# A first-layer output bank released at the residual addition, new slot tables, and identity products ahead of three TensorE jobs

**Profile.** The page is one execution under the profiler, slowest core; times in us unless marked ns, Lnnn a source line. Parts: engine busy times, 40 slices in busy tenths (PEclk is TensorE's granted clock), DMA queues, the critical chain, the costliest instruction groups (busy, mean ns, idle before and its releaser), DMA issues.

```text
span 397.0 us, 9145 instructions; the slowest of 8 cores (394.8 to 397.0 us)
## 1 busy us (share of the span) xinstructions
PE 378.5 (95%) x3172; PEld 318.0 (80%) x3172; DVE 262.4 (66%) x1029; ACT 229.9 (58%) x762; POOL 241.1 (61%) x221
## 2 busy tenths in 40 slices
PE   7799999799998998999999999989999999999996
PEld 6456796588887987798898889877879998888885
DVE  4887638798989788746444645676783699971202
ACT  2687619999888968659526648657674441111100
POOL 2496965889765638878415437787778755950000
PEclk9999988999999999999999999999999999999999
DMA  7814364132501001543301001130411133400002
GB/s 212 245 30 105 109 142 124 55 105 64 152 2 54 2 2 54 157 137 107 107 0 55 2 2 54 54 107 2 82 54 54 54 107 106 140 21 1 0 9 98
DMA packets 9661, 29.51 MB, mean 74 GB/s; under 512 B 1168, under 2 KB 1552, under 8 KB 9616
## 3 DMA queue, kind: packets, MB, share of 16 engines
q1 hardware_dynamic: 9472, 28.91, 25.0%
q10 hardware_dynamic: 144, 0.02, 0.0%
HBM read 27.87 MB, written 1.05 MB: 73 GB/s over the span
## 4 chain that ended last, share of the span: by engine, by line
PE 80%; DVE 6%; POOL 6%; issue 4%; ACT 3%; DVEq 0%; ACTq 0%; POOLq 0%
PE t_mm L72 15%; PE t_mm L74 14%; PE t_mm L73 14%; PE t_mm L856 9%; PE t_sc L846 4%; PE t_o L866 4%; POOL t_probs L1333 3%; PE t_sc L72 3%; PE t_sc L74 3%; PE t_sc L73 3%; PE t_o L900 3%; POOL w_lo L165 3%; ACT t_probs L1033 2%; PE t_mm L780 2%; DVE t_masked L1176 1%
## 5 line engine op out<-in xcount | busy, mean ns | idle before, releaser
L1333 POOL TENSOR_TENSOR t_probs<-t_probs,t_recip 128x512 f32<-128x512 f32 x96 | 103.2, 1079 | 63.0 <-DVE t_recip L1183 62.5
L165 POOL TENSOR_TENSOR w_lo<-stage,w_hi 128x512 fp32r<-128x512 f32 x74 | 100.6, 1379 | 23.9 <-DVE w_hi L158 17.4
L1033 ACT ACTIVATE t_probs<-t_masked,t_neg_max 128x128 f32<-128x128 f32 (+1 forms) x256 | 106.1, 419 | 6.8 <-DVE t_neg_max L1176 4.4
L1176 DVE CUSTOM_DVE_ANT_0 t_masked<-t_sc,mask 128x128 f32<-128x128 f32 (+1 forms) x256 | 67.3, 318 | 7.8 <-issue 7.7
L72 PE MATMUL t_mm<-turned_hi,w_hi 128*128 128x256 f32 x240 | 71.1, 296 | 1.4 <-DVE turned_lo L1122 1.4
L74 PE MATMUL t_mm<-turned_hi,w_lo 128*128 128x256 f32 x240 | 68.1, 284 | 0.0
L73 PE MATMUL t_mm<-turned_lo,w_hi 128*128 128x256 f32 x240 | 68.0, 284 | 0.0
L856 PE MATMUL t_mm<-identity,t_probs 128*128 128x128 f32 x384 | 58.4, 279 | 6.2 <-POOL t_probs L1333 4.9
L856 PEld LDWEIGHTS t_mm<-identity,t_probs 128*128 128x128 f32 x384 | 43.5, 141 | 19.5 <-POOL t_probs L1333 10.4
L1017 ACT ACTIVATE t_probsT<-t_mm 128x512 f32<-128x512 f32 x62 | 36.8, 594 | 33.0 <-PE t_mm L856 32.0
L1033 ACT ACTIVATION_READ_ACCUMULATOR t_probs<-t_masked,t_neg_max 128x1 f32 x256 | 48.8, 191 | 0.0
(11 more groups left out here) (168 smaller groups left out, 785.4 us busy)
## 6 DMA issues: line engine op xcount, KB each, us to landing
stage<-in_weights SPq DMA_DIRECT2D x37, 512.0 KB, 3.7
stage<-in_ctxT SPq DMA_DIRECT2D x4, 512.0 KB, 4.0
t_rows<-in_rows SPq DMA_DIRECT2D x2, 768.0 KB, 5.9
l_c_sb<-in_ctx SPq DMA_DIRECT2D x4, 256.0 KB, 6.6
x_cur<-in_x SPq DMA_DIRECT2D x4, 256.0 KB, 7.0
t_r<-in_ctx SPq DMA_DIRECT2D x2, 512.0 KB, 6.6
out<-t_probsT SPq DMA_DIRECT2D x3, 256.0 KB, 2.1
t_r<-in_rows SPq DMA_DIRECT2D x1, 512.0 KB, 7.7
```

Of the source, the lines that this page charges most:

```text
L165: pool.tensor_tensor(lo, source(self.stage(n)), as_f32(hi), ALU.subtract).then_inc(self.lo_done, 1)
L1033: last = act.activation(probs[:, t % RING, cols], masked[:, t % RING, cols], ACT.Exp, scale=-1.0, bias=neg_max[:, t % RING, n:n + 1], accu ...
L1176: last = dve.tensor_tensor_reduce(out=masked[:, t % RING, cols], in0=sc[t % TOGETHER][:, cols], in1=mask, scale=-1.0, scalar=-MASKED, op0= ...
L1333: pool.tensor_tensor(p, p, recip[:, t % RING, 0:H].unsqueeze(2).to_broadcast([P, H, BANK // H]), ALU.mult).then_inc(scaled, 1)
```

**Old kernel.**

| what | value |
| --- | --- |
| time, median of 3 runs | 397.48 us (lowest 397.43) |
| the profiled execution's own time | 398.9 us |
| its span, slowest of 8 cores (core 3) | 397.0 us (cores: 394.8 to 397.0) |
| TensorE (PE) matmul busy | 378.5 us, 95% of the span, 3172 instructions |
| VectorE (DVE) busy | 262.4 us, 66% |
| ScalarE (ACT) busy | 229.9 us, 58% |
| GpSimd (POOL) busy | 241.1 us, 61% |
| DMA | 29.51 MB, mean 74 GB/s |
| PE busy from 0 to 20 us, and from 380 to 397 us | 15.33 us of 20, 13.68 us of 17 |

**Task.**

```python
# L0, "columns": 1x1 convolutions over the 128 rows, softmax over 512 columns
A = softmax(einsum('bct,bcs->bts', Wn @ inorm(x) + bn, Wm @ inorm(ctx) + bm))
x = Wo @ einsum('bcs,bts->bct', Wl @ ctx + bl, A) + bo + x
# L1, grouped queries: 32 heads of 16, 8 key/value heads, then a layer norm
q, k, v = x @ Wq + bq, ctx @ Wk + bk, ctx @ Wv + bv
x = layernorm(softmax(q @ k.T / 4 + mask1) @ v @ Wo + bo + x) * gamma + beta
# L2: 16 heads of 32, layer norm on the context, tanh gate on the output
a = layernorm(ctx) * ln_gamma + ln_beta
x = x + tanh(gate) * (softmax(mask(q(x) @ k(a).T / sqrt(32))) @ v(a) @ Wo.T)
# L3: latents = x; keys and values from [ctx, x] (256 of them), rms norm, MLP
o = softmax(mask(q(x) @ k([ctx, x]).T / 32)) @ v([ctx, x]) @ out_w + out_b + x
y = gelu(rmsnorm(o) * w @ mlp_w1 + b1) @ mlp_w2 + b2 + x
```

**Modification.** Three things are changed. In layer 1, `finish` now adds 1 to `mm_kept` of the output's bank at the residual addition, which is the last instruction to read the bank; before, the statistics pass behind it did so. The statistics have a semaphore of their own, `y_measured`, and the `summed` one is left to layer 3. Second, the slot tables are made anew: places of jobs, splits, norms, the slots in which values are weighed, the pace of the low parts, and the choices between ScalarE and VectorE. The set of jobs is the same. `LATE`, empty before, names six jobs that are kept one slot later than they are made. Third, `fill` issues 3, 3 and 4 products of the identity with itself (128x128) into the job's own bank ahead of the jobs ("c", 3, 1), ("k", 2, 1) and ("x", 1, 0), once the bank is free and before the job's other waits; the job then overwrites the bank.

```diff
--- before.py
+++ after.py
@@ -257,8 +257,8 @@
 
 L0_MASKS = (10, 19, 21)
 
-L0_NORMS = {-2: [("stats", 1, 0), ("stats", 1, 1)], -1: [("norm", 1, 0), ("norm", 1, 1), ("stats", 2, 0), ("stats", 2, 1)],
-            3: [("norm_by_dve", 2, 1), ("norm", 2, 0), ("stats", 3, 0)], 4: [("stats", 3, 1)], 6: [("norm_by_dve", 3, 0), ("norm", 3, 1)]}
+L0_NORMS = {-2: [("stats", 1, 0), ("stats", 1, 1)], -1: [("norm", 1, 0), ("stats", 2, 0)], 0: [("stats", 2, 1), ("norm", 1, 1)],
+            3: [("stats", 3, 0)], 4: [("norm_by_dve", 2, 1), ("stats", 3, 1), ("norm", 2, 0)], 6: [("norm_by_dve", 3, 0), ("norm", 3, 1)]}
 
 
 class Columns:
@@ -306,65 +306,66 @@
 
 
 
-PLACED = [(-1, -1, ("Mm", -1, 0)), (-1, -1, ("Mn", -1, 0)), (-1, 1, ("Mm", -1, 1)), (-1, 1, ("Mn", -1, 1)), (-1, 2, ("V", -1, 0)),
-          (-1, 6, ("Mn", -1, 2)), (-1, 6, ("Mm", -1, 2)), (-1, 7, ("Mm", -1, 3)), (-1, 7, ("Mn", -1, 3)), (-1, 8, ("V", -1, 1)),
-          (-1, 13, ("k", 0, 0)), (-1, 13, ("x", 0, 0)), (-1, 13, ("V", -1, 2)), (-1, 14, ("x", 0, 1)), (-1, 15, ("q", 0, 0)),
-          (-1, 15, ("q", 0, 3)), (-1, 15, ("q", 0, 1)), (-1, 15, ("q", 0, 2)), (-1, 15, ("V", -1, 3)), (0, 1, ("w", 0, 0)),
-          (0, 2, ("v", 0, 0, 0)), (0, 4, ("x", 1, 0)), (0, 4, ("x", 1, 1)), (0, 6, ("q", 1, 0)), (0, 9, ("q", 1, 1)), (0, 9, ("k", 1, 0)),
-          (0, 10, ("w", 1, 0)), (0, 11, ("v", 1, 0, 0)), (0, 12, ("q", 1, 2)), (0, 12, ("q", 1, 3)), (0, 14, ("o", 0, 0)), (0, 14, ("c", 2, 0)),
-          (0, 14, ("c", 2, 1)), (1, 0, ("k", 2, 1)), (1, 0, ("k", 2, 0)), (1, 2, ("v", 2, 1, 0)), (1, 4, ("k", 2, 2)), (1, 4, ("k", 2, 3)),
...
-SPLITS = [(-1, 5, ("kv1", 0), None), (-1, 9, ("ctx", 0), None), (-1, 11, ("q1", 0), None), (-1, 13, ("q1", 1), None), (-1, 14, ("o1", 0), None),
+PLACED = [(-1, -1, ("Mm", -1, 0)), (-1, -1, ("V", -1, 0)), (-1, -1, ("Mn", -1, 0)), (-1, 1, ("Mm", -1, 1)), (-1, 1, ("Mn", -1, 1)),
+          (-1, 6, ("Mn", -1, 2)), (-1, 7, ("Mn", -1, 3)), (-1, 13, ("k", 0, 0)), (-1, 9, ("V", -1, 1)), (-1, 7, ("Mm", -1, 3)),
+          (-1, 6, ("Mm", -1, 2)), (-1, 13, ("V", -1, 2)), (-1, 13, ("x", 0, 0)), (-1, 15, ("q", 0, 0)), (-1, 14, ("x", 0, 1)),
+          (-1, 15, ("q", 0, 3)), (-1, 15, ("q", 0, 2)), (-1, 15, ("q", 0, 1)), (-1, 15, ("V", -1, 3)), (0, 4, ("x", 1, 0)), (0, 1, ("w", 0, 0)),
+          (0, 2, ("v", 0, 0, 0)), (0, 4, ("x", 1, 1)), (0, 8, ("q", 1, 1)), (0, 5, ("q", 1, 0)), (0, 9, ("w", 1, 0)), (0, 10, ("k", 1, 0)),
+          (0, 11, ("v", 1, 0, 0)), (0, 12, ("q", 1, 3)), (0, 12, ("q", 1, 2)), (0, 14, ("o", 0, 0)), (0, 14, ("c", 2, 0)), (0, 14, ("c", 2, 1)),
+          (1, 0, ("k", 2, 0)), (1, 0, ("k", 2, 1)), (1, 6, ("k", 2, 2)), (1, 4, ("k", 2, 3)), (1, 5, ("o", 0, 1)), (1, 2, ("v", 2, 1, 0)),
...
+SPLITS = [(-1, 5, ("kv1", 0), None), (-1, 10, ("ctx", 0), None), (-1, 11, ("q1", 0), None), (-1, 13, ("q1", 1), None), (-1, 14, ("o1", 0), None),
           (-1, 14, ("o1", 1), None), (0, 3, ("ctx", 1), ("w", 0, 0)), (0, 4, ("k2", 0), None), (0, 8, ("k2", 1), None),
...
-LO_PACE = [(1, 3), (4, 2), (4, 4), (1, 2), (2, 4), (1, 0), (1, 4)]
-
-TURNED_BY_ACT = [[True, False, True, True], [True, False, False, True], [False, False, True, True], [False, True, False, False],
-                 [True, True, False, True], [True, False, True, False], [True, True, True, True]]
-
-KEPT_BY_ACT = {("k", 2, 0), ("k", 2, 2), ("k", 2, 3), ("k", 3, 0), ("k", 3, 1), ("k", 3, 2), ("k", 3, 3), ("k", 4, 0, 1), ("k", 4, 1, 1),
-               ("k", 4, 3, 1), ("k", 5, 0, 0), ("k", 5, 1, 1), ("k", 5, 2, 0), ("k", 5, 3, 0), ("k", 5, 3, 1), ("q", 1, 0), ("q", 1, 2),
-               ("q", 2, 0), ("q", 2, 2), ("q", 3, 0), ("q", 3, 2), ("q", 4, 1), ("q", 4, 2), ("q", 4, 3), ("q", 5, 0), ("q", 5, 3), ("v", 2, 0, 0),
-               ("v", 3, 0, 0)}
-
-WEIGHED_AT = [-9, -4, -1, 4, 8, 12, 17, 20, 24, 29, 32, 35, 40, 43, 48, 53, 56, 61, 65, 68, 72, 76, 79, 84]
-
-HI_BY_ACT = {("ctx", 1), ("ctx", 4), ("ctx", 5), ("down0", 0), ("k2", 0), ("o1", 1), ("o2", 0), ("o2", 1), ("o3", 0), ("o3", 1), ("q2", 0),
-             ("q2", 1), ("q3", 0), ("q3", 1), ("up0", 0), ("up1", 0), ("up1", 1), ("v2", 0), ("v2", 1), ("v3", 1)}
-
-AHEAD = {("Mm", -1, 0), ("Mn", -1, 0), ("Mn", -1, 2), ("k", 2, 2), ("k", 4, 0, 0), ("k", 4, 0, 1), ("k", 4, 1, 1), ("k", 5, 0, 0), ("o", 3, 0),
-         ("o", 5, 1), ("q", 0, 0), ("q", 0, 3), ("q", 3, 1), ("q", 4, 1), ("q", 5, 0), ("u", 0), ("u", 2), ("u", 3), ("v", 0, 0, 0),
-         ("w", 0, 0), ("v", 4, 1, 0), ("v", 4, 1, 1), ("v", 5, 0, 0), ("v", 5, 0, 1)}
-
-CLEARED_AT = (0, 5)
+          (0, 10, ("v2", 0), ("k", 1, 0)), (0, 12, ("v2", 1), ("k", 1, 0)), (0, 15, ("q2", 0), ("q", 1, 3)), (1, 4, ("q2", 1), ("q", 1, 3)),
+          (2, 1, ("k3", 0), ("k", 3, 3)), (2, 3, ("k3", 1), ("k", 3, 3)), (2, 4, ("o2", 0), ("o", 1, 1)), (2, 5, ("o2", 1), ("o", 1, 1)),
+          (2, 5, ("ctx", 4), ("v", 3, 1, 0)), (2, 6, ("v3", 0), ("v", 3, 1, 0)), (3, 1, ("v3", 1), ("v", 3, 1, 0)),
+          (3, 1, ("q3", 0), ("q", 3, 2)), (3, 3, ("q3", 1), ("q", 3, 2)), (3, 4, ("ctx", 5), ("v", 4, 0, 0)), (4, 7, ("o3", 0), ("o", 3, 1)),
+          (4, 9, ("o3", 1), ("o", 3, 1)), (4, 13, ("up0", 0), ("k", 5, 2, 1)), (4, 13, ("up0", 1), ("k", 5, 2, 1)),
+          (5, 4, ("up1", 0), ("q", 5, 1)), (5, 10, ("up1", 1), ("q", 5, 1)), (5, 13, ("down0", 0), ("v", 5, 1, 1)),
+          (5, 18, ("down0", 1), ("v", 5, 1, 1))]
+
+LO_PACE = [(1, 3), (2, 2), (5, 6), (2, 4), (1, 6), (1, 0), (2, 4)]
+
+TURNED_BY_ACT = [[True, False, True, True], [True, False, False, True], [False, False, True, True], [True, False, True, False],
+                 [True, True, True, True], [True, True, True, False], [True, True, True, True]]
+
+KEPT_BY_ACT = {("k", 2, 0), ("k", 2, 1), ("k", 2, 2), ("k", 2, 3), ("k", 3, 0), ("k", 3, 1), ("k", 3, 2), ("k", 3, 3), ("k", 4, 0, 1),
+               ("k", 4, 1, 0), ("k", 4, 3, 0), ("k", 5, 0, 1), ("k", 5, 2, 1), ("k", 5, 3, 0), ("q", 1, 0), ("q", 1, 2), ("q", 2, 0), ("q", 2, 1),
+               ("q", 4, 2), ("q", 4, 3), ("q", 5, 0), ("q", 5, 3), ("v", 2, 0, 0), ("v", 2, 1, 0), ("v", 3, 0, 0)}
+
+WEIGHED_AT = [-9, -4, -1, 4, 8, 12, 16, 20, 24, 28, 32, 35, 40, 43, 48, 52, 56, 62, 66, 68, 74, 76, 79, 85]
+
+HI_BY_ACT = {("ctx", 1), ("ctx", 4), ("down0", 0), ("k2", 0), ("k3", 1), ("o1", 0), ("o1", 1), ("o2", 0), ("o2", 1), ("o3", 1), ("q1", 0),
+             ("q2", 0), ("q2", 1), ("q3", 1), ("up0", 0), ("up1", 0), ("up1", 1), ("v2", 0), ("v2", 1), ("v3", 0), ("v3", 1)}
+
+AHEAD = {("Mm", -1, 0), ("Mn", -1, 0), ("Mn", -1, 2), ("k", 0, 0), ("k", 3, 1), ("k", 4, 0, 0), ("k", 4, 0, 1), ("k", 4, 1, 1), ("k", 5, 0, 0),
+         ("k", 5, 1, 0), ("o", 5, 1), ("q", 0, 0), ("q", 0, 2), ("q", 0, 3), ("q", 1, 2), ("q", 3, 1), ("q", 4, 1), ("q", 5, 0), ("u", 3),
+         ("v", 0, 0, 0), ("v", 4, 1, 0), ("v", 4, 1, 1), ("v", 5, 0, 0), ("v", 5, 0, 1)}
+
+CLEARED_AT = (0, 7)
 
 SPINS = {"fold": 12, "Mm": 0, "Mn": 2, "high": 0}
 
-LATE = set()
+LATE = {("k", 3, 0), ("k", 3, 3), ("k", 5, 3, 0), ("q", 1, 3), ("v", 4, 0, 1), ("v", 5, 1, 1)}
+FILLED = {("c", 3, 1): 3, ("k", 2, 1): 3, ("x", 1, 0): 4}
 
 RESIDUAL_LEAD = 2
 
-NORMS = {2: ((0, 2), (0, 6), (0, 10)), 3: ((1, 1), (1, 2), (1, 4))}
+NORMS = {2: ((0, 2), (0, 6), (0, 10)), 3: ((1, 0), (1, 2), (1, 4))}
 
 
 def at(session, slot):
@@ -570,7 +571,7 @@
         scored, max_done, exp_done, recip_done, scaled, weighed = (
             sem(n) for n in ("scored", "max_done", "exp_done", "recip_done", "scaled", "weighed"))
         o_hi_done, o_kept, pads_cleared = sem("o_hi_done"), sem("o_kept"), sem("pads_cleared")
-        residual_ready, summed, result = sem("residual_ready"), sem("summed"), sem("result")
+        residual_ready, summed, result, y_measured = sem("residual_ready"), sem("summed"), sem("result"), sem("y_measured")
         y_aggregated, y_var_ready, y_rstd_ready, y_centred = (
             sem(n) for n in ("y_aggregated", "y_var_ready", "y_rstd_ready", "y_centred"))
         c_stats_done, c_aggregated, c_var_ready, c_rstd_ready, c_centred, c_normed = (
@@ -739,9 +740,17 @@
                 if w in SPINS and b == 0:
                     spin(w)
 
+            def fill(job):
+
+                at_least(pe, mm_kept[jobs.bank(job)], jobs.before(job))
+                for _ in range(FILLED.get(job, 0)):
+                    pe.matmul(mm[jobs.bank(job)][:, 0:P], identity[:, :], identity[:, :], start=True, stop=True)
+
             def make(job):
                 kind, e = job[0:2]
                 to = mm[jobs.bank(job)]
+                if job in FILLED:
+                    fill(job)
                 if kind == "u":
                     part, n = divmod(job[1], 4)
                     pe.wait_ge(stream.lo_done, stream.split_by((f"up{part}", 1)))
@@ -1207,17 +1218,19 @@
                 n = normed_units.index(u)
                 dve.wait_ge(residual_ready, n + 1)
                 to = x if layer == 1 else r[:, group * G + b, :]
-                dve.tensor_tensor(to, mm[k][:, :], to, ALU.add).then_inc(summed, 1)
-                dve.wait_ge(summed, n + 1)
```

(10 more changed lines are left out.)

**After the run.** Run time stayed within half a per cent, up by 0.24%.

The change made the kernel slower by a quarter of a per cent: the ratio to the kernel before is 1.0024, with a 95% interval of 1.0014 to 1.0034. Without the executions in which a core ran at a lowered clock, the kernel takes about 397.3 us before and 398.2 us after on the same chip, 0.9 us apart.

What follows compares the result with a forecast made beforehand. The prediction took TensorE's order of work to bound the kernel, with about 10.5 us of idle time open. Its terms, 0.7 + 1.0 + 0.3 - 0.2 = 1.8 us off 397.5, gave 395.7 us, between 393.3 and 398.2.

Steps and rivals of the forecast that it cites:

- The new tables: Jobs, weight splits and norms moved by a slot or two: 1.0 us gained of 10.5 us open TensorE idle time.
- The early bank release: First-layer output bank released at the addition: removes at most the one 0.7 us TensorE wait ending with the statistics pass.
- The identity products: Ten on TensorE at 0.11 us each, 1.1 us if they fit no wait; counted as 0.2 us lost.
- The clock: Lowered clock on cores 2 and 3 between 50 and 70 us, ending 1.3 us behind: 0.3 us won back.
- The rival named for a slower kernel: Six jobs keep their bank a slot longer, three banks rotate: next turn waits some 0.5 us each, 400.3 us; no own chance.

**Why the forecast was wrong.**

It was 395.7 us, 1.8 us faster; measured was a kernel 0.24% slower (0.14 to 0.34%), about 0.9 us. What bounds the kernel was read right: TensorE's order of work. Its products are the same in both kernels but for the ten with the identity, so the difference lies in where it waits. None of the four terms of the sum came out at its size, and the largest had the wrong sign.

**The new tables: counted as 1.0 us of gain, measured as 1.1 us of loss.** The argument was that moving jobs by a slot or two (a slot is one tile's turn, and every engine walks the slots in order) leaves the same sums and can only trim the waits. By slot 60 the changed kernel is ahead, but with a third of the size, 0.34 us; on the way it was as much as 1.39 us behind. Then one entry costs 1.43 us. The last values of the first sequence in layer 3's first session are weighed one slot later, in the slot of the output job that needs them, and behind the weighing stands a chain: ScalarE copies the sums as the high part, VectorE subtracts for the low part, and the output's products start when both are there. TensorE stands still for 1.12 us in front of them (the other 0.3 us no row names). This is the main cause of the slower kernel. With that entry alone changed the old kernel is slower by 1.43 us (ratio 1.0029, 1.0018 to 1.0041), somewhat more than the whole change. With that entry alone put back the changed kernel is level with the old one (1.0002, 0.9991 to 1.0014) and not ahead of it, since a few slots further it then gives back 0.42 us in a wait for GpSimd. So the gain of 1.0 us isn't there without the bad entry either.

Why a single slot costs so much is seen on VectorE and GpSimd, core 4, in the changed kernel (start and length in us):

```profile
250.50 1.04 POOL L1346 TENSOR_TENSOR t_probs<-t_probs,t_recip 128x512 f32<-128x512 f32 x1
250.53 2.75 DVE L158 CAST w_hi<-stage 128x512 fp32r<-128x512 f32 x2 [0.61 <-PE t_mm L74]
251.63 2.78 POOL L165 TENSOR_TENSOR w_lo<-stage,w_hi 128x512 fp32r<-128x512 f32 x2
...
251.98 0.59 ACT L1036 ACTIVATE t_oT_hi<-t_o 128x512 fp32r<-128x512 f32 x1
...
253.98 0.66 DVE L1205 TENSOR_TENSOR t_oT_lo<-t_o,t_oT_hi 128x512 fp32r<-128x512 f32 x1
```

and in the same kernel with the weighing back in its old slot:

```profile
250.86 0.69 DVE L1205 TENSOR_TENSOR t_oT_lo<-t_o,t_oT_hi 128x512 fp32r<-128x512 f32 x1 [0.41 <-ACT t_oT_hi L1036]
251.02 1.04 POOL L1346 TENSOR_TENSOR t_probs<-t_probs,t_recip 128x512 f32<-128x512 f32 x1
252.21 0.76 DVE L158 CAST w_hi<-stage 128x512 fp32r<-128x512 f32 x2 [0.66 <-PE t_mm L74]
```

In the changed kernel the high part is there at 252.57 us, but the low part is made only at 253.98 us. VectorE walks its slots in order, and in slot 61 it has the two casts of a weight for the MLP ahead of it. They wait for a projection that ends before the late weighing and after the early one; so here they come first, at 250.53 us, start 0.03 us behind an instruction of GpSimd and take 2.75 us together with it, where the same two take 0.76 us at 252.21 us, once GpSimd has finished. The masks of slot 62 follow, and only then the low part. In the old kernel with the late weighing alone the two casts stand ahead of it too and take 2.34 us. What the casts' length and what their place adds to the wait wasn't tried apart. The Trainium skill says that VectorE and GpSimd work through strict first-in first-out queues (page PSUM — Partial Sum Buffer, section "Engine vs sequencer instructions"); the trace agrees, as the low part stays behind casts that nobody needs yet.

**The early bank release: counted as 0.7 us, measured as none.** Alone in the old kernel it gives 1.0002 (0.9992 to 1.0012). The wait it removes, for the statistics pass that held a bank, is real, 0.7 us on TensorE, but the tiles behind it are paced by VectorE and GpSimd, whose order and times it doesn't touch. TensorE is 0.74 us early in slot 16 and not early at all in slot 20: 0.43 us of that go in a new wait for VectorE's copy of a turned tile. The forecast took a wait removed from the busiest engine for time saved, and didn't ask what the next waits behind it would do.

**The identity products: counted as 0.2 us, measured as none, with a wrong price.** One was priced at 0.11 us like a transpose. It is two instructions, 0.11 us apart, so 0.22 us, and ten are 2.2 us of TensorE. That they cost nothing (no slot's scores start more than 0.02 us apart with and without them) has the reason that the forecast gave for part of them: they fill time in which TensorE would have waited, 1.0 us of it at the turn of the layer's input x.

**The clock: counted as 0.3 us, not a term at all.** The forecast set out to win back part of a lowered clock between 50 and 70 us (0.81 of full clock for 15.1 us, on two cores). But that was in the profiled execution, which took 398.9 us; the 397.5 us from which the forecast subtracts is the median of executions of which two took 397.4 and 397.5 us, so most of that loss wasn't in it.

The rival named for a slower kernel, six jobs that keep their bank a slot longer and cost some 0.5 us each, to 400.3 us, isn't what happened. (Six times 0.5 us on 397.5 us would be 400.5 us, and the 0.5 us came from no measured wait.) Of the changed kernel's waits one, of 0.3 us at 92 us, ends at the copy of such a job, and with the weighing alone put back the kernel ends within 0.2 us of the old one. What the six do by themselves wasn't tried. Nor was it tried which of the moves ahead of slot 12 gives the 1.12 us there, and which of those up to slot 20 take it away.

**What to carry to other kernels.**

In a kernel whose engines walk one table of slots, a consumer needs room for the whole chain behind its producer, on the other engines' queues too: look at what stands ahead of each link there, not at the lengths of the links. Removing a wait of the busiest engine gains only if the next wait behind it isn't set by an engine that kept its pace; date the same piece of work in both traces, slot by slot, and the gain that is repaid shows at once. When many table entries change together, such a dated list finds the one that costs, and a kernel with that entry alone tests it.

**What the runs showed of the hardware.**

- A cast of 128x512 on VectorE takes 0.42 us by itself and up to 1.53 us when it starts while GpSimd is in a two-input operation (in the changed kernel, core 7, over all 36 casts of weights: 398 ns least, 424 median, 1532 longest). The Trainium skill, page SBUF — State Buffer, section "SBUF: two separate sides", has the port pair that the two share as an exclusive lock, whose loser waits for the whole instruction; the pairs of rows above agree, 2.75 us against 0.76 us for the same two casts. So do single ones of the 36: one that started when GpSimd's operation had 0.23 us left took 0.51 us, one with 1.24 us left took 1.52 us. 17 of them took over 0.5 us.

```profile
L158 DVE CAST w_hi<-stage x36: 398/424/1532, 23.6 to 353.2; 128x512 fp32r<-128x512 f32 x36
```

- A float32 product of 128 columns with the identity shows as two matmul instructions 0.112 us apart; a transpose of the same size shows as one.
- TensorE's clock fell to its lower level, 1.2 GHz, for 3.4 us on single cores, behind stretches in which the engine was little used. In the changed kernel without identity products, core 3, it was busy for 1.37 of 3.40 us and then was granted half (the clock is the third number from the end):

```profile
69.30:72.70 3.40, 1.37 (x11) 1.13 (x11) 2.71 (x8) 3.16 (x11) 3.02 (x4) 1.00 0.23 66
72.70:76.10 3.40, 3.40 (x18) 3.40 (x18) 3.32 (x19) 2.61 (x11) 3.40 (x4) 0.52 0.22 88
```

  Core 2 of the same run was hardly more used there and kept its clock, so little use alone doesn't tell which core falls:

```profile
69.30:72.70 3.40, 1.50 (x12) 1.02 (x10) 2.71 (x6) 3.14 (x12) 3.15 (x4) 1.00 0.00 0
72.70:76.10 3.40, 3.26 (x39) 2.88 (x43) 3.32 (x23) 3.40 (x14) 3.40 (x4) 1.00 0.44 154
```

  The Trainium skill, page TensorE: Matmul & The Clock Gate, section "What's actually happening", says that the array runs at 1.2 GHz unless activity releases it; the fall behind a little used stretch agrees, and why core 2 kept its clock no run shows.
- What such a stretch costs depends on where it lies. Core 3 above ended at 396.8 us, no later than others of that run (396.0 to 396.8 us); GpSimd was busy for all of the slow stretch and VectorE for 3.32 of 3.40 us, which fits that they set the pace there. In the changed kernel with q(1,2) put back behind the turned tile, three cores fell at 93 to 94 us and ended at 398.1 to 398.8 us, the others at 396.3 to 397.3 us.
- Whether the identity products keep the clock up is open. The changed kernel had a mean clock below 0.9975 on 1 of 136 cores (over all executions compared) and, with the weighing put back, on 3 of 88; without the products it was 11 of 56 on the same chip as the 3 of 88. But on another chip they made no difference to the kernel before (6 of 80 with, 11 of 136 without), and the old kernel with late weighing had 1 of 80 without any. A mean doesn't tell where the stretch lay, and only one execution of each kernel has a trace that does.
